# Mixer weights in four awaited groups, a first convolution piece on three weight planes, and a new order of the mixer steps

**Profile.** The page is one execution under the profiler, slowest core; times in us unless marked ns, Lnnn a source line. Parts: engine busy times, 40 slices in busy tenths (PEclk is TensorE's granted clock), DMA queues, the critical chain, the costliest instruction groups (busy, mean ns, idle before and its releaser), DMA issues. The chain is left out here.

```text
span 2700.1 us, 41147 instructions
## 1 busy us (share of the span) xinstructions
PE 2486.2 (92%) x12776; PEld 1952.1 (72%) x12776; DVE 2059.2 (76%) x5770; ACT 1557.9 (58%) x3270; POOL 809.3 (30%) x1298
## 2 busy tenths in 40 slices
PE   7999999968989899998989989897988759999997
PEld 7999999955656566565656656564877648888886
DVE  8877777727878777887877778786996657777776
ACT  4333333327777777777777787775664424455553
POOL 2211111113242322324232232321112356633332
PEclk9999999969999999999999999998998879999999
DMA  4333333349000000000000000000122455422221
GB/s 151 105 99 99 99 100 100 99 138 285 1 1 1 1 1 1 1 1 1 1 1 1 1 1 1 1 1 8 48 61 86 130 169 149 143 64 56 65 63 26
DMA packets 122147, 158.99 MB, mean 59 GB/s; under 512 B 14700, under 2 KB 96772, under 8 KB 121040
## 3 DMA queue, kind: packets, MB, share of 16 engines
q1 hardware_dynamic: 111728, 135.25, 17.8%
q0 software_dynamic: 10208, 21.10, 2.3%
HBM read 99.81 MB, written 60.01 MB: 59 GB/s over the span
## 5 line engine op out<-in xcount | busy, mean ns | idle before, releaser
L290 PE MATMUL conv<-x_hi,w_hi 128*128 128x360 f32 (+1 forms) x1120 | 362.0, 323 | 18.4 <-DVE x_lo L238 18.4
L292 PE MATMUL conv<-x_hi,w_lo 128*128 128x360 f32 (+1 forms) x1120 | 362.4, 324 | 0.0
L291 PE MATMUL conv<-x_lo,w_hi 128*128 128x360 f32 (+1 forms) x1120 | 361.9, 323 | 0.0
L563 POOL TENSOR_SCALAR rs_shift<-mv 106x4 f32<-106x4 f32 x192 | 67.6, 352 | 823.8 <-DVE mv L707 822.1
L644 ACT ACTIVATE rows<-ps,rs_shift,rs_r 106x128 f32<-106x128 f32 x768 | 288.8, 466 | 32.5 <-POOL rs_shift L569 32.3
L719 DVE SCALAR_TENSOR_TENSOR u<-m,dw,u 128x424 f32<-128x424 f32 x384 | 252.0, 656 | 53.6 <-ACT u L669 46.3
L577 PE MATMUL ps<-xx_hi,w_hi 128*128 128x424 f32 x512 | 261.6, 511 | 4.8 <-ACT keep L681 1.7
L1516 ACT ACTIVATE tile_silu<-tile_up 128x256 f32<-128x256 f32 x320 | 122.9, 384 | 235.4 <-PE tile_up L1592 235.4
L613 PE MATMUL ps<-u,kh_w 128*128 128x424 f32 x512 | 233.4, 560 | 14.9 <-ACT u L659 14.5
L1504 POOL DMA_INDIRECT out<-tile_out,tile_rows x160 | 157.6, 985 | 266.6 <-DVE tile_out L1556 241.9
L290 PEld LDWEIGHTS conv<-x_hi,w_hi 128*128 128x128 f32 x1120 | 212.0, 189 | 18.4 <-issue 18.4
(11 more groups left out here) (228 smaller groups left out, 6425.6 us busy)
## 6 DMA issues: line engine op xcount, KB each, us to landing
x_stage<-in_x SPq DMA_DIRECT2D x144, 360.0 KB, 3.1
tile_rows<-rows_by_slot SPq DMA_DIRECT2D x160, 130.0 KB, 2.2
e<-rows_by_token SPq DMA_DIRECT2D x106, 130.0 KB, 2.7
rows_by_slot<-pad_row SPq DMA_DIRECT2D x1, 10790.0 KB, 45.1
rows_by_slot<-pad_row SPq DMA_DIRECT2D x1, 10010.0 KB, 74.8
rows_by_token<-base_rows SPq DMA_DIRECT2D x26, 264.0 KB, 4.3
rows_by_token<-xn_rows SPq DMA_DIRECT2D x26, 256.0 KB, 2.7
e<-in_e SPq DMA_DIRECT2D x3, 1152.0 KB, 8.7
```

Of the source, the lines that this page charges most:

```text
L290: nc.tensor.matmul(out, w_hi[:, j, w, :], v_hi, start=first, stop=False)
L291: nc.tensor.matmul(out, w_hi[:, j, w, :], v_lo, start=False, stop=False)
L292: mm = nc.tensor.matmul(out, w_lo[:, j, w, :], v_hi, start=False, stop=last)
```

**Old kernel.**

| what | value |
|---|---|
| median of 3 runs | 2700.3 us (2698.55 to 2702.33) |
| time of the profiled execution | 2701.88 us |
| span of the profiled execution | 2700.1 us |
| busy over the span: TensorE, VectorE, ScalarE, GpSimd | 92%, 76%, 58%, 30% |
| TensorE busy from 720 to 1800 us | 1023.40 of 1080.00 us, granted clock 0.97 |
| TensorE busy from 20 to 40 us; VectorE there | 20.00 us; 19.79 us |
| TensorE busy from 560 to 590 us | 0.00, 3.10 and 9.01 of 10 us each |

**Reference program.**

```python
h = _L0_tok_ref(x, W, b)          # 7x7 convolution, stride 3, padding 3: (16,128,60,108) -> (16,720,128)
h = concatenate([h, txt], axis=1) # 848 tokens of 128 features per image
h = h + _L0_attn_ref(_layernorm(h), ...)   # the mixer
h = h + _L0_ffn_ref(_layernorm(h), ...)    # 8 experts, 2 per token, and a shared one

def _L0_attn_ref(x, ...):
    x = causal_conv(x, 0)         # 4 taps per feature, then a 128x128 product
    x = layernorm(x, ln1_g, ln1_b)
    x = min_gru(x, f_w[0]) + x    # gates from a 128x256 product, scan over the tokens
    for i in range(3):
        x = mlp(layernorm(x, ln2_g[i], ln2_b[i]), ...)   # 128 -> 512 -> 128
        x = causal_conv(x, i + 1)
        x = min_gru(x, f_w[i + 1]) + x
    return mlp(layernorm(x, ln2_g[3], ln2_b[3]), ...)
```

**Change tried.** The convolution's bias is loaded ahead of the first weights, and ScalarE runs one small activation on it before the weights are waited for. The seven weight splits of a row group are cut in three and four, with the split of the piece between them, on ScalarE and VectorE; TensorE waits for three, five or seven splits by the piece's kind. The mixer's loads come in another sequence on four semaphores, and the folds are ordered by group. The strings of three engines are new, that of GpSimd differs in one pair, and the lags of the streams (LATE) are as before.

```diff
-                weights(0)
-                piece(0)
-                sp.dma_start(bias[:], tok_b).then_inc(small_in, 16)
+                sp.dma_start(bias[:], tok_b).then_inc(small_in, 16)
+                weights(0)
+                piece(0)
...
                 act.wait_ge(small_in, 16)
+                op(warm[:], bias[:], ACT.Copy)
                 for n in range(NPC):
                     b, k = divmod(n, NPIECE)
-                    if b == 0 and k % STR == 0:
-                        split_weights(k // STR)
+                    new = b == 0 and k % STR == 0
+                    if new:
+                        split_weights(k // STR, slice(0, FIRST))
                     split(n)
+                    if new:
+                        split_weights(k // STR, slice(FIRST, NSPLIT))
...
-                    if b == 0 and k % STR == 0:
-                        rest_weights(k // STR)
+                    new = b == 0 and k % STR == 0
+                    if new:
+                        rest_weights(k // STR, slice(0, FIRST))
+                        rest(n)
+                        rest_weights(k // STR, slice(FIRST, NSPLIT))
                     if b == 0 and k in (1, 4):
                         sum_weights((k + 2) // STR)
                     if n + 1 < NPC:
                         add(n + 1)
-                    rest(n)
+                    if not new:
+                        rest(n)
...
-                    if b == 0 and s == 0:
-                        pe.wait_ge(w_split_lo, NSPLIT * (r + 1))
+                    if b == 0:
+                        pe.wait_ge(w_split_lo, NSPLIT * r + NEEDED[s])      # NEEDED = (3, 5, 7)
...
 ORDER = {
-    "pe": "0323133130111201013121230103022201332013100002003010212122322223133003333012201121311112103300301210"
-          "0320212012032223321003310131302233211121103300301021000321022122223203303313303110221321111023100300"
-          "300032101221223212332332",
+    "pe": "0331233110312010232111101003232210323013001002000023112122220320130332333031321211211303121013003000"
+          "2110220132213322220310333103310212111110233020011000312001223222221020311031312323033331211012303003"
+          "012003120202123221332332",
...
-            loads = [(pw, "pw"), (pwn, "pwn"), (f32, "f"), (w132, "w1"), (w2, "w2"), (ident, "ident"), (dw, "dw"), (dwb, "dwb"),
-                     (pwb, "pwb"), (ln1g, "ln1g"), (ln1b, "ln1b"), (ln2g, "ln2g"), (ln2b, "ln2b"), (b1, "b1"), (b2, "b2")]
+            gate_loads = [(pwn, "pwn"), (f32, "f"), (pwb, "pwb")]
+            mlp_loads = [(w132, "w1"), (ln2g, "ln2g"), (ln2b, "ln2b"), (b1, "b1")]
+            other_loads = [(ident, "ident"), (dw, "dw"), (dwb, "dwb"), (ln1g, "ln1g"), (ln1b, "ln1b"), (b2, "b2"), (pw, "pw")]
...
+                    sp.dma_start(w2[:], p["w2"]).then_inc(w2_in, 16)
...
-                    pe.wait_ge(loaded, 16 * len(loads))
+                    pe.wait_ge(gate_in, 16 * len(gate_loads))
...                                              # gate folds
+                    mm.then_inc(gate_folded, 1)
+                    pe.wait_ge(mlp_in, 16 * len(mlp_loads))
...                                              # folds of b1
+                            if e == 0:           # first "down" product of a stream
+                                pe.wait_ge(w2_in, 16)
...
+                pe.wait_ge(other_in, 16 * len(other_loads))   # likewise on ScalarE and VectorE
                 pe.wait_ge(pads, PADS)
                 run_pairs(order["pe"], do)
```

More of the change, by code:

```diff
@@ L66, in conv_phase @@
         w_lo = sb("w_lo", [D, KSZ, NPLANE, D], F32R)
-        bias = sb("tok_bias", [D, 1])
+        bias, warm = sb("tok_bias", [D, 1]), sb("conv_first_activation", [D, 1])
         stage = [sb(f"x_stage{k}", [D, 2, ROWS3, HALF_W]) for k in range(STAGES)]
@@ L106, in weight_splits @@
                     (single(pair2), 1.0, to(w_hi, 9, 1), to(w_lo, 9, 1))]
-        NSPLIT = 7
+        NSPLIT, FIRST = 7, 3
+        NEEDED = (FIRST, 5, NSPLIT)
         def loaded(eng, n):
@@ L156, in _, with split_weights @@
                 op = nc.scalar.activation
-                def split_weights(r):
+                def split_weights(r, some):
                     act.wait_ge(w_in[r], 16)
                     act.wait_ge(w_sum, 2 * (r + 1))
-                    for src, scale, hi, _ in weight_splits(r):
+                    for src, scale, hi, _ in weight_splits(r)[some]:
                         op(hi, src, ACT.Copy, scale=scale).then_inc(w_split_hi, 1)
@@ L205, in sum_weights, with rest_weights @@
                     tt(minus[:, own, :], outer[:, own, :], raw[:, own, 3, :], ALU.subtract).then_inc(w_sum, 1)
-                def rest_weights(r):
-                    for k, (src, scale, hi, lo) in enumerate(weight_splits(r)):
+                def rest_weights(r, some):
+                    for k, (src, scale, hi, lo) in list(enumerate(weight_splits(r)))[some]:
                         dve.wait_ge(w_split_hi, NSPLIT * r + k + 1)
@@ L300 @@
 ORDER = {
-    "pe": "0323133130111201013121230103022201332013100002003010212122322223133003333012201121311112103300301210"
-           "0320212012032223321003310131302233211121103300301021000321022122223203303313303110221321111023100300"
-           "300032101221223212332332",
[L304 to L308, removed]
+    "pe": "0331233110312010232111101003232210323013001002000023122112220320130332333031321211211303121013003000"
+           "2110220132213322220310333103310212111110233020011000312001223222221020311031312323033331211012303003"
+           "012003120202123221332332",
+    "act": "1101002220312313002000321222113300133020023102102111330023032213132312210301331010221101323002231032"
+            "1203031321212010103301113202020212130230213102313223300113033202101123232333",
+    "dve": "0123300102220233131000302202121120301323332001011130130002221023133222033233011132111213100030120020"
+            "210233223012112031313112312300010312220300202233230213101333231201113132",
+    "pool": "002233002211330022113311002233110022113300223311",
 }
@@ L418, in mixer_phase @@
             f32, w132 = sbt("f32", [D, LAYERS, 2 * D]), sbt("w132", [D, LAYERS, HID])
-            loads = [(pw, "pw"), (pwn, "pwn"), (f32, "f"), (w132, "w1"), (w2, "w2"), (ident, "ident"), (dw, "dw"), (dwb, "dwb"),
-                     (pwb, "pwb"), (ln1g, "ln1g"), (ln1b, "ln1b"), (ln2g, "ln2g"), (ln2b, "ln2b"), (b1, "b1"), (b2, "b2")]
-            loaded = sems("mixer_weights_in")
+            gate_loads = [(pwn, "pwn"), (f32, "f"), (pwb, "pwb")]
+            mlp_loads = [(w132, "w1"), (ln2g, "ln2g"), (ln2b, "ln2b"), (b1, "b1")]
+            other_loads = [(ident, "ident"), (dw, "dw"), (dwb, "dwb"), (ln1g, "ln1g"), (ln1b, "ln1b"), (b2, "b2"), (pw, "pw")]
+            gate_in, mlp_in = sems("mixer_gate_weights_in"), sems("mixer_up_weights_in")
+            other_in, w2_in = sems("mixer_other_weights_in"), sems("mixer_down_weights_in")
+            gate_folded = sems("mixer_gate_folded_psum")
             folded = sems("mixer_folded_psum")
@@ L429, in _ @@
                 def _(sp):
-                    for dst, name in loads:
-                        sp.dma_start(dst[:], p[name]).then_inc(loaded, 16)
+                    for dst, name in gate_loads:
+                        sp.dma_start(dst[:], p[name]).then_inc(gate_in, 16)
+                    for dst, name in mlp_loads:
+                        sp.dma_start(dst[:], p[name]).then_inc(mlp_in, 16)
+                    for dst, name in other_loads:
+                        sp.dma_start(dst[:], p[name]).then_inc(other_in, 16)
+                    sp.dma_start(w2[:], p["w2"]).then_inc(w2_in, 16)
                 @block.tensor
                 def _(pe):
-                    pe.wait_ge(loaded, 16 * len(loads))
+                    pe.wait_ge(gate_in, 16 * len(gate_loads))
                     for i in range(1, LAYERS):
                         nc.tensor.matmul(kh_ps[i][:, 0:2 * D], pwn[:, i, :], f32[:, i, :], start=True, stop=True)
+                    for i in range(1, LAYERS):
+                        for k in range(2):
+                            mm = nc.tensor.matmul(bias_ps[:, 2 * i + k:2 * i + k + 1], f32[:, i, k * D:(k + 1) * D],
+                                                  pwb[:, i:i + 1], start=True, stop=True)
+                    mm.then_inc(gate_folded, 1)
+                    pe.wait_ge(mlp_in, 16 * len(mlp_loads))
                     for i in range(LAYERS):
[L440 to L443, removed]
                         for j in range(HT):
@@ L450, in _ @@
                 def _(act):
[L451 to L454, removed]
+                    act.wait_ge(gate_in, 16 * len(gate_loads))
                     nc.scalar.activation(kh_w[:, 0, :], f32[:, 0, :], ACT.Copy)
-                    act.wait_ge(folded, 1)
+                    act.wait_ge(gate_folded, 1)
                     for i in range(1, LAYERS):
                         nc.scalar.activation(kh_w[:, i, :], kh_ps[i][:, 0:2 * D], ACT.Copy)
```

(12 more changed lines are left out.)

**Outcome.** Faster: a run takes 0.53% less time than it did.

The changed kernel takes 2686.65 us (median of 5 runs, 2685.75 to 2687.93) against 2700.3 us before (median of 5 runs by now, 2692.12 to 2702.33); the ratio is 0.9947 with an interval of 0.9935 to 0.9959, so it is 0.53% faster. The forecast was 2684 us.

The account below looks back on a forecast made before the run. The prediction took TensorE as the engine to follow at all three places. Gains of 3 us (convolution start), 8 us (mixer weights) and 5 us (step order) summed to 16 us, so 2684 us, range 2656 to 2705.

Parts of the forecast that it names:

- the sum of 16 us: Whole kernel: 3 us from the convolution's start, 8 from the mixer's weights and 5 from the step order, giving 2684 us.
- Mixer weights: Between convolution and mixer: folding starts near 568 us while the second load group lands, steps near 582, about 8 us earlier.
- Convolution start: First image: table load under the weight transfer, four splits moved later; TensorE starts 4 us earlier, 3 us gained.
- about 1 us may come back as a stall: Convolution start: VectorE's work is only reordered, so about 1 us of the 4 us earlier start may be lost.
- 19.79 of 20 us busy: Convolution, from 20 us on: VectorE's busy time before the change, given as ground for about 1 us of stall.
- Order of the steps: Mixer: new strings shorten TensorE's 43 us of waits for normed rows and u by a tenth to a fifth, 5 us.
- The forecast's ceiling: Mixer, 720 to 1800 us: TensorE busy 1023.40 of 1080.00 us, so reordering can win at most 57 us.
- The way to the other side: Mixer: new order holds TensorE 3 us longer in eight turns, 24 us, outweighing 11 us: 2713 us; chance of slower 0.13.

**Why the forecast of 2684 us came out near, with the convolution step wrong.**

The change made the kernel 0.53% faster, 2686.65 us against 2700.3. The main cause is that TensorE folds the mixer's first weights while the others are still being loaded. With the 15 loads back on one semaphore, and the folds as before, the kernel took 2696.94 us, and the ratio to the kernel before rose from 0.9947 to 0.9981, which is 9.2 us. That the sum of 16 us came near the measured 13.7 is in part luck: the 3 us forecast for the convolution did not come, the loads gave 2 us more than forecast, and the term for the order rests on a reason that did not hold.

**Mixer weights, forecast 8 us: right, a little small.** The forecast had TensorE start to fold near 568 us, when the first group of loads had landed, and the mixer's steps near 582. The first fold ran at 567.30 (576.90 before), the rest of the weights landed under it, and the steps began at 580.15 (590.46 before). The term measured 10.3 us in the trace and 9.2 us in the times. What the forecast left out is that small pieces left the end of the block: ScalarE and VectorE now copy the folded gate weights and biases while TensorE folds the MLP biases, and TensorE stood idle for 0.75 us between its last fold and the first step, where it was 1.45 us. Keeping the new sequence, but waiting for all loads before the first fold, gave 2694.96 us: by the ratios 5.9 of the 9.2 us are the separate wait's. The profiled execution of that run met a higher clock in the folds (9.72 us from the first fold to the first step instead of 12.85), which hides a part of the wait's worth there, so the rest is not settled.

**Convolution start, forecast 3 us: wrong.** The forecast had TensorE start 4 us earlier and lose 1 us of it again. The start itself came as forecast: 14.68 us instead of 18.42. The step that failed is "about 1 us may come back as a stall": all of it came back. The second image began 0.22 us earlier than before and the phase ended 0.17 us later. With the convolution phase of before put back, the kernel took 2687.84 us, ratio 0.9941 against 0.9947, no difference that the intervals could show. Two waits took most of the gain back. In an unbroken stretch TensorE's products start 0.16 us apart; by that measure the two waits cost 1.0 and 1.5 of the 3.5 us lost in the first image, and three shorter pauses, near 36, 39 and 51 us, cost another 0.9. Ahead of the second piece, a GpSimd operation of 20 elements per partition lasted from 13.18 us until VectorE's run without a gap had ended at 20.62; the high part of that piece, its low rest and TensorE waited behind it. With that one column written by ScalarE the stall went and the phase ended 1.39 us earlier. Later in the first image TensorE waited 1.26 us for VectorE. With the column on ScalarE, VectorE was busy 33.39 of the 34 us up to that point, and TensorE still waited; the reordering took none of VectorE's work away. The same sign, 19.79 of 20 us busy, stood in the forecast, but it was read as a small reserve where it meant none. So with the earlier start it was VectorE's work, not TensorE's start, that bound the first image; the late start had given VectorE the time to stay ahead. This is read from busy time and waits; no run gave VectorE less work.

**Order of the steps, forecast 5 us: the reason is not borne out, and the size is not settled.** With the old strings put back the kernel took 2690.86 us, ratio 0.9964 against 0.9947: 4.6 us, with intervals that overlap a little. In the traces of these two kernels the steps took 1286.74 and 1286.40 us, only 0.34 apart; against the kernel before, with 1289.27, it was 2.87. The forecast expected the gain from shorter waits for normed rows and gate inputs. The waits for the rows grew, from 30.5 to 46.8 us, those for the gate input u went, and TensorE's idle time in a turn rose by 1.5 us; its busy time for the same products fell by 1.8 us. The forecast's ceiling, the 57 us of TensorE's idle time from 720 to 1800 us, took busy time as fixed; there it fell from 1023.40 to 1011.10 us. A higher clock is not the reason, since the granted clock of that turn was 0.97 against 0.98 before. Why those products take less time in the new order was not tried.

**The way to the other side** (each of the eight turns 3 us longer in the new order, 2713 us) did not come: a plain turn takes 157.1 us against 157.4.

Two numbers blur the sum. Single turns take about 2 us more at a lower mean of the granted clock (159.0 us at 0.95 in the changed kernel, where its neighbour took 157.2 at 0.97), in both orders; in the run with the convolution of before, and the same mixer, no such turn came, and the steps took 1282.5 us where they took 1286.4 in the profiled run of the changed kernel. And the untouched expert phase varies by 4 us from trace to trace. So terms below 4 us have to be read at their own stage, not from the end.

**What to carry to other kernels.**

A block that ends in a barrier and begins with loads is worth splitting by what its first computation needs: with three of fifteen loads awaited first, most of 12 us of folding went under the rest of the transfer. Before moving an engine's start forward, ask which engine feeds the stretch behind it and how much slack that one has; if the feeder is already busy without a gap, as VectorE was here, the earlier start turns into stalls. A wait total is a poor ceiling for a reordering: here the waits of TensorE grew by 1.5 us a turn, and the turn still became 0.3 us shorter.

**What the runs showed of the hardware.**

While VectorE ran without a gap, tiny operations of GpSimd could take far longer than half a microsecond. In the changed kernel two of them, 20 elements per partition each, span 7.83 us from 13.18, and ScalarE's next operation begins at 20.87, just behind the end of VectorE's run at 20.62; with the first of them moved to ScalarE the next two took 7.96 us. In the kernel before, the same operation took 0.50 us at 14.13 while VectorE was busy too, and two of them took 4.42 us from 31.09, so what lets one through and holds the other is not shown. The two lines of the kernel before:

```profile
14.13 0.50 POOL L149 TENSOR_SCALAR x_sums<-x_stage 128x20 f32<-128x20 f32 x1 [5.48 <-DMA x_stage<-in_x]
...
31.09 4.42 POOL L149 TENSOR_SCALAR x_sums<-x_stage 128x20 f32<-128x20 f32 x2 [5.00 <-DVE x_lo L238]
```

The Trainium skill, SBUF — State Buffer, section "SBUF: two separate sides", states that VectorE operations with two SBUF inputs and GpSimd operations that read SBUF exclude each other, and that whichever starts first holds the shared pair for its whole instruction. That GpSimd stood while VectorE ran agrees with that, but the 7.83 us span some fourteen instructions of VectorE, none longer than 1.64 us, and the 0.50 us in the kernel before show that a busy VectorE alone does not always hold GpSimd up.

The granted clock after the gap between the phases differed from run to run: with all loads awaited before the first fold it was 0.98 from 579 to 582 us, after 16 us without a product and 3 us of folds; in the changed kernel it stayed at 0.50, the lower of the two levels (1.2 GHz), through all its folds, and the 32 small products took 6.96 us instead of 4.92.
